# Layer 1 slot attention: projections read in PSUM, w's norm by TensorE, all pair masks on GpSimd

## The diff under test

- No copy of the projections to `pre`: the first tap (ScalarE) and the other three (VectorE) read PSUM. A shifted tap writes only the columns it has (255, 254, 253 of 256), so the projection's two banks stay taken until its last tap. The order becomes w, k, q, v.
- Taps move: 6 groups of 4 lie in `levels` (before 8), 2 in `softmax` (1), 4 in `mixing` (3).
- The decay gate is one Sigmoid from PSUM in place of Abs, Exp, Ln, a subtraction on VectorE, and Exp. The output gate is a copy and Sigmoid in place of Exp, Ln, Exp.
- The squares of w are taken by ScalarE in the mixing before; TensorE sums them (8 products with a column of ones). w is turned at the end of `mixing`, and `bw_tok` is made from PSUM ahead of the norm of the outputs. The copy of the turned w, its square and its reduction on VectorE are gone.
- The pairs are copied out of PSUM by ScalarE in place of VectorE.
- GpSimd makes the masks of all 7 levels: 6, 5, 4, then the mask of a chunk's own tokens, then 3 to 0, each of these after the products of the level three above.

The diff, cut to its core:

```diff
-    ORDER = (K, W, Q, V)
-    IN_BANK = (6, 4, 6, 0)
+    ORDER = (W, K, Q, V)
+    IN_BANK = (2, 6, 2, 0)
+    FIRST_IN_BANK = (2, 6, 4, 0)
+    GATE_BANK = 6
+    SUMS_BANK = 2
...
-                        project(2, n + 1, 2)
+                        project(0, n + 1)
...
-                        if l in DVE_MASKS:
-                            pe.wait_ge(pairs_masked, len(DVE_MASKS) * n + NL - l)
-                        else:
-                            pe.wait_ge(late_pairs_masked, (NL - len(DVE_MASKS)) * (n + 1) - l)
+                        pe.wait_ge(pairs_masked, NL * (n + 1) - l)
...
+                        if ahead and l in (NL - 1, NL - 2):
+                            pe.wait_ge(state_ready, 2 * n + 2)
+                            project(1, n + 1, (NL - 1 - l,))
...
+                    if ahead:
+                        pe.wait_ge(conv_step, convolved(0, n + 1))
+                        project(2, n + 1, (0,))
+                    turn_scores(0)
+                    turn_scores(1)
+                    if ahead:
+                        project(2, n + 1, (1,))
+                        pe.wait_ge(conv_step, convolved(1, n + 1))
+                    pe.wait_ge(heads.out_loaded, 32 * (n // B) + 32)
+                    pe.wait_ge(state_ready, 2 * n + 2)
+                    for h in range(HG):
+                        last = nc.tensor.matmul(c.psum[:, GATE_BANK + h // 2, (h % 2) * T:(h % 2 + 1) * T],
+                                                w_gate[:, h * P:(h + 1) * P],
+                                                gate_T[:, :], start=True, stop=True)
+                    last.then_inc(gate_done, 1)
+                    if ahead:
+                        project(3, n + 1, (0,))
+                    pe.wait_ge(gate_copied, n + 1)
+                    turn_weights(0)
+                    if ahead:
+                        project(3, n + 1, (1,))
+                    turn_weights(1)
...
+                    if ahead:
+                        turn_w(n + 1)
...
+                def turn_w(m):
+                    pe.wait_ge(w_squared, m + 1)
+                    pe.wait_ge(conv_step, convolved(2, m))
+                    for i in range(U):
+                        h = i // HG * 2 + i % 2
+                        last = nc.tensor.matmul(c.psum[:, SUMS_BANK, i:i + 1], w_sq[:, h, place_of(h, i // 2 % 2)],
+                                                c.ones[:, 0:1], start=True, stop=True)
+                    last.then_inc(w_summed, 1)
+                    pe.wait_ge(gates_ready, 4 * m + 4)
+                    for i in range(U):
+                        last = nc.tensor.transpose(bank_of(i, 6), chunk(W, i), c.ident)
+                    last.then_inc(w_turned, 1)
...
-                def take(p, m, bank):
-                    if 4 * m + p >= 2:
-                        act.wait_ge(conv_step, convolved(p - 2, m))
-                    act.wait_ge(projected, 4 * m + p + 1)
-                    nc.scalar.activation(pre[:, p % 2, :, PAD:PAD + T], c.banks(bank, 2, T), ACT.Copy
-                                         ).then_inc(pre_ready, 1)
...
                 def first_tap(p, m):
-                    w = ORDER[p]
-                    act.wait_ge(pre_ready, 4 * m + p + 1)
+                    w, bank = ORDER[p], in_bank(p, m)
+                    act.wait_ge(projected, 4 * m + p + 1)
                     for h in range(HG):
-                        last = nc.scalar.activation(conv_in(w)[:, h, :], pre[:, p % 2, h, PAD:PAD + T], ACT.Copy,
+                        last = nc.scalar.activation(act_in[:, w, h, :],
+                                                    c.psum[:, bank + h // 2, (h % 2) * T:(h % 2 + 1) * T], ACT.Copy,
                                                     scale=conv_all[:, min(w, V), m * HG + h, TAPS - 1:TAPS])
                     last.then_inc(first_tap_done, 1)
+                def square_w(m):
+                    act.wait_ge(silu_done, 4 * m + 1)
+                    nc.scalar.activation(w_sq, act_in[:, W, :, :], ACT.Square).then_inc(w_squared, 1)
+                def w_rnorm_of(m):
+                    act.wait_ge(eps_added, m + 1)
+                    nc.scalar.activation(sums[:, :], sums[:, :], ACT.Ln).then_inc(log_done, 1)
+                    act.wait_ge(log_done, m + 1)
+                    nc.scalar.activation(sums[:, :], sums[:, :], ACT.Exp, scale=-0.5).then_inc(w_rnorm, 1)
...
                 def softmax(n, ahead):
-                    act.wait_ge(gate_done, n + 1)
-                    for h in range(HG):
-                        last = nc.scalar.activation(gate[:, h, :],
-                                                    c.psum[:, 6 + h // 2, (h % 2) * T:(h % 2 + 1) * T],
-                                                    ACT.Exp, bias=minus_bias_all[:, n * HG + h:n * HG + h + 1], scale=-1.0)
-                    last.then_inc(gate_exp, 1)
+                    if ahead:
+                        act.wait_ge(s_state_done, n + 1)
+                        first_tap(2, n + 1)
...
                 def gates(m):
-                    steps = g_temp[:, :, :].rearrange("p u n -> p (u n)").rearrange("p (h t) -> p h t", h=HG)
-                    act.wait_ge(g_ready, m + 1)
-                    nc.scalar.activation(firsts[:, 0:2, :, 0], steps[:, 0:2, 1:P + 1], ACT.Exp).then_inc(gates_ready, 1)
-                    nc.scalar.activation(firsts[:, 2:4, 0:P - 1, 0], steps[:, 0:2, P + 1:T], ACT.Exp).then_inc(gates_ready, 1)
-                    nc.scalar.activation(firsts[:, 0:2, :, 1], steps[:, 2:4, P - 1:T - 1], ACT.Exp).then_inc(gates_ready, 1)
-                    nc.scalar.activation(firsts[:, 2:4, 1:P, 1], steps[:, 2:4, 0:P - 1], ACT.Exp).then_inc(gates_ready, 1)
-                def decay_logs(m):
+                    steps = c.banks(GATE_BANK, 2, T)
                     act.wait_ge(g_lin_done, m + 1)
-                    nc.scalar.activation(g_temp[:, :, :], c.banks(2, 2, P), ACT.Abs).then_inc(g_abs, 1)
-                    act.wait_ge(g_abs, 2 * m + 1)
-                    nc.scalar.activation(g_temp[:, :, :], g_temp[:, :, :], ACT.Exp, scale=-1.0).then_inc(g_abs, 1)
-                    act.wait_ge(g_abs, 2 * m + 2)
-                    nc.scalar.activation(g_temp[:, :, :], g_temp[:, :, :], ACT.Ln, bias=1.0).then_inc(g_log, 1)
+                    nc.scalar.activation(firsts[:, 0:2, :, 0], steps[:, 0:2, 1:P + 1], ACT.Sigmoid).then_inc(gates_ready, 1)
+                    nc.scalar.activation(firsts[:, 2:4, 0:P - 1, 0], steps[:, 0:2, P + 1:T], ACT.Sigmoid
+                                         ).then_inc(gates_ready, 1)
+                    nc.scalar.activation(firsts[:, 0:2, :, 1], steps[:, 2:4, P - 1:T - 1], ACT.Sigmoid
+                                         ).then_inc(gates_ready, 1)
+                    nc.scalar.activation(firsts[:, 2:4, 1:P, 1], steps[:, 2:4, 0:P - 1], ACT.Sigmoid
+                                         ).then_inc(gates_ready, 1)
                 def mixing(n, ahead):
-                    act.wait_ge(gate_exp, n + 1)
-                    nc.scalar.activation(gate[:, :, :], gate[:, :, :], ACT.Ln, bias=1.0).then_inc(gate_log, 1)
-                    act.wait_ge(gate_log, n + 1)
-                    nc.scalar.activation(gate[:, :, :], gate[:, :, :], ACT.Exp, scale=-1.0).then_inc(gate_ready, 1)
+                    act.wait_ge(gate_copied, n + 1)
+                    for h in range(HG):
+                        last = nc.scalar.activation(gate[:, h, :], gate[:, h, :], ACT.Sigmoid,
+                                                    bias=bias_all[:, n * HG + h:n * HG + h + 1])
+                    last.then_inc(gate_ready, 1)
                     if ahead:
-                        decay_logs(n + 1)
-                        silus(n + 1, 0, 3)
-                        if n + 2 < STEPS:
-                            take(0, n + 2, 6)
-                        silus(n + 1, 3, 4)
-                        nc.scalar.preload_act_table_set(EXP_LN)
+                        act.wait_ge(grown, 2 * (NL - 1) * n + 2)
+                        gates(n + 1)
+                        silus(n + 1, 0, 1)
+                        square_w(n + 1)
+                        silus(n + 1, 1, 4)
+                    nc.scalar.preload_act_table_set(EXP_LN)
                     act.wait_ge(grown, 2 * (NL - 1) * (n + 1))
                     nc.scalar.activation(halves(a_start_T[:, 0, :], 0, BANK_KIND, NL - 1, 0, 2),
                                          halves(aT[:, HG, :], 0, BANK_KIND, NL - 1, 0, 2), ACT.Copy
                                          ).then_inc(a_start_copied, 1)
                     if ahead:
-                        gates(n + 1)
+                        w_rnorm_of(n + 1)
...
+                        act.wait_ge(bw_turned, m + 1)
+                        nc.scalar.activation(bwT[:, :, :, :], c.banks(6, 2, P), ACT.Copy).then_inc(bwT_ready, 1)
+                    if n is not None:
                         squares(1)
                     if m is not None:
```

(144 more changed lines are left out.)

149 lines of the change are left out of this document (44 added, 105 removed).

## The program it belongs to

```python
def short_conv(x, w):                      # 4 causal taps, then silu
    xp = jnp.pad(x, ((0, 0), (3, 0), (0, 0)))
    return jax.nn.silu(sum(xp[:, i:i + t] * w[:, i] for i in range(4)))
def l2norm(x):
    return x * jax.lax.rsqrt(jnp.sum(x * x, axis=-1, keepdims=True) + 1e-06)
# H = 16 heads, DK = DV = M = 128
q, k, v, w = short_conv(h @ Wq, cq), short_conv(h @ Wk, ck), short_conv(h @ Wv, cv), short_conv(h @ Ww, cw)
g = jax.nn.log_sigmoid(h @ Wf1 @ Wf2)
beta = jax.nn.sigmoid(h @ Wb)
w = l2norm(w)                              # per head
def step(carry, xs):                       # over the tokens
    gt = jnp.exp(g_t); bw = b_t[:, :, None] * w_t
    Sk = Sk * gt[:, :, None, :] + k_t[..., :, None] * bw[:, :, None, :]
    Sv = Sv * gt[..., None] + bw[..., None] * v_t[:, :, None, :]
    a = jax.nn.softmax(jnp.einsum('bhd,bhdm->bhm', q_t, Sk) * DK ** -0.5, axis=-1)
    return (Sk, Sv), jnp.einsum('bhm,bhmd->bhd', a, Sv)
gate = h @ Wg1 @ Wg2 + bg2
o = o * jax.lax.rsqrt(jnp.mean(o * o, axis=-1, keepdims=True) + 1e-5) * norm_w * jax.nn.sigmoid(gate)
return o @ Wo
```

## Baseline

| | before |
|---|---|
| time, median of 3 runs | 781.21 us (777.92 to 782.94) |
| the profiled execution: its time | 787.17 us |
| its span on the slowest core (core 6) | 785.1 us |
| spans of the 8 cores | 767.4 to 785.1 us |
| PE busy | 643.8 us, 82% |
| VectorE (DVE) busy | 459.0 us, 58% |
| ScalarE (ACT) busy | 378.6 us, 48% |
| GpSimd (POOL) busy | 56.2 us, 7% |
| the stage of the change | about 385 to 724 us of the span |

### One profiled run, no edit

How to read it: one execution, slowest core, us unless ns; L and a number is a source line. 1 busy time by engine, 2 the same in 40 slices (tenths; PEclk the granted TensorE clock), 3 DMA queues, 4 the chain that set the end, 5 groups by cost and what they waited for, 6 DMA issues and landing times. The chain is left out here.

```text
span 785.1 us, 10144 instructions; the slowest of 8 cores (767.4 to 785.1 us)
## 1 busy us (share of the span) xinstructions
PE 643.8 (82%) x3724; PEld 562.4 (72%) x3724; DVE 459.0 (58%) x1014; ACT 378.6 (48%) x922; POOL 56.2 (7%) x42
## 2 busy tenths in 40 slices
PE   3789998998978975977988787967796767775997
PEld 2558987997977974766777676956695656764776
DVE  1574646746745232122097889898989898475231
ACT  1555574574483352031285548554755574343420
POOL 1100010010001002000000300030003000300000
PEclk9979999999999998877587778999999989879899
DMA  7730300300001002400258101030000000000400
GB/s 179 232 95 1 94 1 28 94 1 28 2 2 27 2 1 43 156 1 0 19 134 217 47 3 39 11 111 22 20 13 28 1 1 13 30 0 6 148 0 14
DMA packets 40381, 36.56 MB, mean 47 GB/s; under 512 B 15321, under 2 KB 30508, under 8 KB 40332
## 3 DMA queue, kind: packets, MB, share of 16 engines
q1 hardware_dynamic: 40332, 35.91, 16.6%
HBM read 35.65 MB, written 0.26 MB: 46 GB/s over the span
## 5 line engine op out<-in xcount | busy, mean ns | idle before, releaser
L2482 DVE SCALAR_TENSOR_TENSOR s_act_in<-s_pre,s_conv_all,s_act_in 128x256 f32<-128x256 f32 x144 | 76.8, 593 | 10.1 <-ACT s_act_in L2279 9.8
L1087 DVE SCALAR_TENSOR_TENSOR d_qkv<-d_pre,d_conv_all,d_qkv 128x256 f32<-128x256 f32 x144 | 62.0, 495 | 5.3 <-ACT d_qkv L948 4.9
L2123 PE MATMUL psum<-s_sq,s_lefts 128*128 128x128 f32 x224 | 41.1, 342 | 16.5 <-DVE s_sq L2590 11.5
L2123 PEld LDWEIGHTS psum<-s_sq,s_lefts 128*128 128x128 f32 x224 | 36.0, 236 | 22.2 <-issue 11.2
L2067 PE MATMUL psum<-s_pairs_level,s_uj 128*128 128x128 f32 x224 | 34.2, 296 | 20.3 <-DVE psum L2537 18.8
L780 PE MATMUL psum<-d_X,d_a_all 128*128 128x128 f32 x384 | 48.6, 281 | 2.5 <-ACT d_X L970 2.5
L720 PE MATMUL psum<-hT,h_w_in 128*128 128x256 f32 x192 | 46.1, 391 | 5.0 <-ACT d_v_tok L963 3.3
L780 PEld LDWEIGHTS psum<-d_X,d_a_all 128*128 128x128 f32 x384 | 45.9, 196 | 3.9 <-issue 3.1
L1137 DVE COPY_PREDICATED d_X<-lower_pair_masks,psum 128x256 f32<-128x256 uint32 x40 | 19.9, 497 | 49.1 <-PE psum L810 49.1
L2067 PEld LDWEIGHTS psum<-s_pairs_level,s_uj 128*128 128x128 f32 x224 | 29.6, 204 | 24.3 <-issue 14.1
L720 PEld LDWEIGHTS psum<-hT,h_w_in 128*128 128x128 f32 x192 | 36.3, 196 | 10.7 <-ACT d_v_tok L963 4.1
(11 more groups left out here) (370 smaller groups left out, 1470.7 us busy)
## 6 DMA issues: line engine op xcount, KB each, us to landing
ahead<-L_ffn_routed_w SPq DMA_DIRECT2D x2, 1408.0 KB, 15.0
h_w_in<-L_attn_wq SPq DMA_DIRECT2D x4, 512.0 KB, 4.3
h_w_in<-L_attn_wk SPq DMA_DIRECT2D x4, 512.0 KB, 6.4
h_w_in<-L_attn_wv SPq DMA_DIRECT2D x4, 512.0 KB, 7.7
h_w_o<-L_attn_wo SPq DMA_DIRECT2D x4, 512.0 KB, 4.5
h_w_in<-L_attn_Wk SPq DMA_DIRECT2D x4, 512.0 KB, 5.0
h_w_in<-L_attn_Ww SPq DMA_DIRECT2D x4, 512.0 KB, 6.5
h_w_in<-L_attn_Wq SPq DMA_DIRECT2D x4, 512.0 KB, 6.5
```

The lines of the kernel that those rows point to most:

```text
L1087: nc.vector.scalar_tensor_tensor(to, pre[:, w, h, tap:tap + T], conv_all[:, w, tap, m * HG + h:m * HG + h + 1], to, ALU.mult, ALU.add).the ...
L2123: last = nc.tensor.matmul(bank_of(r, l % 2), lefts[:, l, r, :], right_pair(aT[:, half * HG, :], r % 2 * P, BANK_KIND, l), start=True, stop ...
L2482: nc.vector.scalar_tensor_tensor(to, pre[:, p % 2, h, at:at + T], conv_all[:, min(w, V), m * HG + h, tap:tap + 1], to, ALU.mult, ALU.add). ...
```

## Timing with the edit

New time over old: 1.0165, so slower.

The changed kernel takes 794.22 us (median of 4 runs), the kernel before 781.65 us beside it: a ratio of 1.0165, 95% interval 1.0121 to 1.0209. It is slower by 1.65%, some 12.6 us; the forecast was 761 us, faster.

A forecast was written before the change was run, and what follows sets the result against it. VectorE was taken to bound the stage (68.3 of 77.9 us a step). 12 us from three full steps, about 7 at the start and 1 from the last made 20: 781.2 to 761 us, 8 in 10 between 748 and 776.

The forecast's parts named there:

- 12 from the three full steps: Full steps of the stage: about 4 us kept per step, 12 us for the three.
- moving groups of taps out of the levels costs 1.5 us per step: Two groups of taps, 3.3 us, leave gaps in the levels and only partly fill others in softmax and mixing: 1.5 us back.
- VectorE bounds the stage: In the changed stage VectorE is busy 68.3 of 77.9 us a step, TensorE 61.0, ScalarE 45.7.
- the forecast's 8 us per step: VectorE loses three masks, 1.88 us, and five passes of 1.22 us each: about 8 of 68 us a step.
- the taps at the same cost from PSUM: VectorE's taps should cost the same when they read PSUM.
- The 1.5 us for GpSimd's early masks: Three more GpSimd masks beside the norm of the outputs and the ladder hold VectorE up: 1.5 us back.
- The 7 us at the start: At the start w's norm no longer stands behind the last taps and the blocks: about 7 us saved.
- The last step with what follows it: The last step was to give 1 us.
- The norm of the outputs and w's norm: Norm of the outputs now waits on ScalarE, which also turns out the pairs there; about 4 us per step kept.
- The way to a slower kernel that the prediction named: Softmax: PSUM banks held until the last tap delay taps and exponentials; with GpSimd's masks, 3 us a step more, 791 us.

The follow-up runs named there:

- the second series: Changed kernel rerun beside the same with q's taps ahead of the maximum and the kernel before: 841.99, 815.23 and 809.43 us, at lower granted clocks.

## Review

### Why the prediction was wrong

The forecast was 761 us, 20 less than before, of which 12 from the three full steps (a step: 4 of the 16 heads, from one start of the ladder to the next). The kernel takes 794.2 us, 12.6 more. On core 0 these three steps grew by 16.9 us in all.

- **The step that failed: that moving groups of taps out of the levels costs 1.5 us per step.** This is the main cause of the result. The change put q's projection behind the last level, and with it q's three groups of taps (5.0 us of VectorE) behind the maximum of the scores and not ahead of it. The gap ahead of the maximum, in which VectorE waits for TensorE's chain from the own products to the turned scores, stands empty, 4.76 us; behind it VectorE waits 2.13 us for q's first tap, which ScalarE makes ahead of the exponentials when the projection is there. From the maximum to the mixing takes 12.7 us in place of 8.0, in each of three steps. With q's projection made between the levels, its first tap ahead of the copies of the scores and its other taps back in the gap and right behind the maximum, and all else unchanged, it takes 7.2 us and a step 75.7 to 77.1 us in place of 81.9; the three steps of the core that ran at the high clock were 16.3 us shorter together, and its stage 335.7 us in place of 353.6 (343.7 before).
- **"VectorE bounds the stage" was true by its busy time (68 of 78 us of a step), but the chain through TensorE and ScalarE lay close behind.** More work left VectorE than the forecast's 8 us per step: 11.8. The forecast took the taps at the same cost from PSUM, but before the change GpSimd held them up: the 48 taps of a step were busy for 25.9 us, and are for 19.9. Still, with q's taps back in the gap and 11 us less work than before, the two later steps were only 1.3 and 2.6 us shorter than before, not 4, and the first 4.5 longer.
- **The 1.5 us for GpSimd's early masks had the right mechanism and the wrong size.** In the first step they run in the middle of the ladder and make it 12.2 us long in place of 7; TensorE is idle for 6.31 us meanwhile, and the next stretch, at a granted clock of 0.70, takes 9.8 us where it takes 7.2 at 1.00 in the second step. In later steps most of the masks fall on waits and cost the ladder 0.6 us. With the masks begun only after the ladder, the first step took 85.9 us against 90.9 at the same low clock: 3.8 us of it in the ladder, 1.1 behind it.
- **The 7 us at the start were reached only on some cores.** From the turned inputs to the first ladder the profiled execution took 8.3 us less on core 0 (48.65 to 40.31), but there TensorE's clock in the first 11 us was 0.98 after and 0.77 before, so a part of it is luck. On four cores, the two slowest among them, it was 2.2 or 2.3 us less. On one of these, core 3, TensorE's first products ran at the lower of its two clocks (0.50 in those 11 us), and k's first tap, although k was projected, waited on ScalarE behind the copy of the bias, which TensorE turns only after q's projection.
- **The last step with what follows it was 1.4 us longer on core 0, not 1 shorter.**
- **The norm of the outputs and w's norm gave less than hoped.** The stretch from the end of the mixing to the next ladder went from 18.2 to 17.3 us, though 6.8 us of VectorE's passes left it (the copy of w, its square and sum, the pairs, three masks). The chain of squares, exponent and turn through ScalarE and TensorE sets it now, with one wait of 2.9 us (1.6 before) for ScalarE's second squares, which now queue behind its copy of the turned `bw_tok`.
- **The way to a slower kernel that the prediction named** (projections hold their banks until their last tap, so first taps and exponentials come late in softmax; 3 us per step, 791 us, a sum without the 7 us saved at the start) has the right place and not the right reason: 4.7 us were lost there per step, but w's taps had freed the banks 10.9 us before q's projection started (527.57 and 538.49 us of core 3's span), and with the banks held just as long the projection fitted between two levels. Slower by more than 1% had a chance of 0.06, although it could be read from the diff that q's projection stands behind the levels and that no tap is left between the last scaling and the maximum.

### What to carry to other kernels

When a filler is moved, look at the gap that it leaves and the place where it lands: filler in a wait that another engine sets is free, and the same instructions one wait later are paid in full. An operand that stays in PSUM saves its copy but ties the bank to its last reader. Write down for each bank who must be done before the next writer, and then put the next projection at the first place where that holds: here it stood 10.9 us behind it, and that cost 16.3 us over the three steps. Busy time taken from the busiest engine is worth only what it gives until the next chain sets the pace: here some 11 us less work per step made two of three steps 1 to 3 us shorter, with q's taps put back. And one flaw can hide a sound change: with q's taps back and GpSimd's masks begun after the ladder, cores at a granted clock of 0.92 to 0.93 had spans some 15 us shorter than in the kernel before (759.3 against 774.9 us), though the time of the slowest core, at lower clocks, did not show it (803.5 against 794.3).

### What the runs showed of the hardware

**GpSimd held up VectorE's instructions with two inputs in SBUF, and not those with one in PSUM.** Before, four taps from `pre` took 3.48 us beside two masks of GpSimd and 1.66 alone. The changed kernel's taps have one input in PSUM and took 1.64 us beside a mask of 1.30 us (at 521.24 us on core 3), while products of two SBUF tiles took 1.40 to 2.56 us in place of 0.43; with the masks begun after the ladder they took 0.43 again. The Trainium skill, "SBUF — State Buffer", section "Who interferes with whom", says that a VectorE instruction with two SBUF inputs contends with a GpSimd instruction that reads SBUF, and one with at most one SBUF input, outside the two-port modes, does not; this case's trace agrees, with these numbers.

**A low granted clock cost the steps of the two kernels very differently.** The kernel before, core 3, two steps:

```profile
494.78:573.34 78.56, 70.17 (x382) 62.22 (x381) 67.82 (x135) 45.98 (x104) 8.07 (x5) 0.78 0.14 41
573.34:650.39 77.05, 55.49 (x350) 48.97 (x349) 68.81 (x136) 43.55 (x99) 7.75 (x5) 0.93 0.04 11
```

At a mean granted clock of 0.78 in place of 0.93 its step is 1.5 us longer here, and 0.2 us longer than the 78.34 us that core 0 took at 0.93; over all cores its full steps took 76.9 to 79.2 us at 0.77 to 0.82 and 77.0 to 78.4 at 0.89 to 0.93. The changed kernel goes from 81.9 us at 0.90 to 87.9 at 0.75, and with q's taps moved from 75.7 at 0.91 to 84.5 at 0.75. A likely reading, which no run tested alone, is that VectorE's filler covers TensorE's chain and hides a slow TensorE, and that the chain becomes the step once the filler is gone. It holds for these steps alone: over the whole execution the kernel before loses too (cores at 0.92 to 0.93 took 769.7 to 776.0 us in the second series, those at 0.85 to 0.87 took 805.3 to 819.5). The mean granted clock of all cores in the second series was 0.859 for the changed kernel, 0.875 with q's taps moved and 0.895 for the kernel before; whether the changed kernels bring the lower clock on themselves stays open.
